# Attention and S4D kernel: score masking, output gather and several small operations moved between engines

**Trace summary.** How to read it: one execution, slowest core, us unless ns; L and a number is a source line. 1 busy time by engine, 2 the same in 40 slices (tenths; PEclk the granted TensorE clock), 3 DMA queues, 4 the chain that set the end, 5 groups by cost and what they waited for, 6 DMA issues and landing times. The chain is left out here.

```text
span 1806.4 us, 33378 instructions
## 1 busy us (share of the span) xinstructions
PE 1547.0 (86%) x11138; PEld 960.0 (53%) x11138; DVE 1384.0 (77%) x3030; ACT 844.0 (47%) x1527; POOL 920.2 (51%) x1250
## 2 busy tenths in 40 slices
PE   0559489999999999999998587999998887999997
PEld 0558234444444444444443344878887445887886
DVE  7970467777777777777763577999998778999997
ACT  7442145565555555665554454433332443333332
POOL 1540223333333333333322377888886567888885
PEclk9999689999999999999998798999999888999999
DMA  2011311111111111111110300000001000000001
GB/s 98 0 24 24 100 39 46 48 48 41 42 39 43 47 47 47 47 46 38 36 43 7 119 24 19 1 0 0 0 0 30 18 1 1 1 0 0 0 6 42
DMA packets 87186, 54.88 MB, mean 30 GB/s; under 512 B 26433, under 2 KB 85313, under 8 KB 86721
## 3 DMA queue, kind: packets, MB, share of 16 engines
q1 hardware_dynamic: 87104, 53.87, 10.8%
HBM read 18.70 MB, written 9.44 MB: 16 GB/s over the span
## 5 line engine op out<-in xcount | busy, mean ns | idle before, releaser
L596 DVE TENSOR_REDUCE mx<-fill_ps 128x2 f32<-128x1024 f32 (+3 forms) x384 | 395.2, 1043 | 108.3 <-PE fill_ps L742 74.3
L486 ACT ACTIVATE p_sb<-tile_ps 128x1024 f32<-128x1024 f32 x320 | 327.3, 1023 | 209.4 <-PE tile_ps L765 209.4
L435 POOL TENSOR_SCALAR_AFFINE_SELECT p_sb<-p_sb 128x256 f32<-128x256 f32 (+1 forms) x448 | 190.8, 442 | 448.8 <-ACT p_sb L486 448.4
L780 PE MATMUL o_ps<-p_sb,v_aug 128*32 128x512 f32 (+3 forms) x2048 | 193.9, 452 | 0.7 <-POOL p_sb L435 0.6
L1792 PE MATMUL z_ps<-fold,dft 128*128 128x128 f32 x1536 | 186.8, 278 | 5.9 <-DVE fold L1699 3.5
L1792 PEld LDWEIGHTS z_ps<-fold,dft 128*128 128x128 f32 x1536 | 176.8, 192 | 15.2 <-DVE fold L1699 12.9
L1753 PE MATMUL z_ps<-ew,xmT 128*128 128x512 f32 x256 | 150.7, 673 | 28.6 <-DVE odd L1613 17.4
L1802 PE MATMUL w_ps<-wout,yg 128*128 (+1 forms) x512 | 150.0, 393 | 11.1 <-ACT yg L1519 8.7
L1816 PE MATMUL y_ps<-idft,yc 128*128 128x128 f32 x768 | 124.6, 286 | 35.7 <-DVE yc L1676 27.5
L735 PE MATMUL fill_ps<-ks,qs 62*128 62x512 bf16 (+3 forms) x1024 | 135.4, 302 | 8.4 <-DMA ks<-parts 6.2
L765 PE MATMUL tile_ps<-qs,ks 64*128 64x512 bf16 (+3 forms) x1024 | 126.0, 304 | 12.9 <-ACT p_sb L486 12.8
(11 more groups left out here) (192 smaller groups left out, 3197.0 us busy)
## 6 DMA issues: line engine op xcount, KB each, us to landing
qs<-parts SPq DMA_DIRECT2D x96, 128.0 KB, 2.4
ks<-parts SPq DMA_DIRECT2D x96, 128.0 KB, 2.4
x_sb<-in_x SPq DMA_DIRECT2D x16, 256.0 KB, 2.8
x_scratch<-x SPq DMA_DIRECT2D x16, 256.0 KB, 2.3
kdft<-in_kdft SPq DMA_DIRECT2D x1, 2304.0 KB, 8.5
qs<-mrow SPq DMA_DIRECT2D x128, 4.0 KB
xin<-x_scratch SPq DMA_DIRECT2D x16, 128.0 KB, 2.1
xin<-x_scratch SPq DMA_DIRECT2D x32, 64.0 KB, 2.1
```

The source lines that it names most:

```text
L435: last = nc.gpsimd.affine_select(out=blk, in_=blk, compare_op=ALU.is_ge, fill=0.0, base=0, pattern=[[0, 4 if i == 4 else 2], [way, P]], ch ...
L486: nc.scalar.activation(p_sb[:, k % 2, i], tile_ps[:, :, :], ACT.Exp).then_inc(exped, 1)
L596: nc.vector.tensor_reduce(dst, src, AX.X, ALU.max).then_inc(reduced, 1)
L780: last = mm(o_ps[32 * j:32 * j + 32, i * P:S], v_aug[:, ppar, i, pk * HG + j, :], p_sb[:, pk % 2, t, b, col:col + S - i * P], start=i == 0 ...
```

**Timings so far.**

| what | value |
|---|---|
| time, median of 3 runs | 1806.86 us (1803.38 to 1810.33) |
| the profiled execution's own time, and its span | 1808.22 us, 1806.4 us |
| busy share: TensorE, VectorE, ScalarE, GpSimd | 86%, 77%, 47%, 51% |
| mean granted TensorE clock | 0.957 |
| attention, 350 to 950 us: transposes of `o_sb` on TensorE | x204, 33.0 us busy, 7.4 us idle before them |
| attention, 300 to 1000 us: VectorE normalisation `xn<-x_sb` | x52, 14.4 us busy |
| attention, 300 to 1000 us: VectorE product, 128x128, one input in PSUM | 291 ns each |
| S4D, 1330 to 1800 us: VectorE product, 128x512, one input in PSUM | 677 ns each |
| S4D, 1330 to 1800 us: VectorE `sym`, 128x256; GpSimd `fold`, 128x256 | 407 ns, 729 ns each |

**Reference program.**

```python
xn = _layernorm(x)
x = x + _L0_attn_ref(xn, ...) + _L0_ffn_ref(xn, ...)     # 16 heads of 8; causal, with ALiBi; ffn: ternary weights, relu
xn = _layernorm(x)
x = x + _L1_attn_ref(xn, ...) + _L1_ffn_ref(xn, ...)
# _L0_attn_ref
scores = jnp.einsum('bhqd,bhkd->bhqk', q, k) * scale - slopes * rel
scores = jnp.where(causal_mask, jnp.finfo(scores.dtype).min, scores)
out = jnp.einsum('bhqk,bhkd->bhqd', jax.nn.softmax(scores, axis=-1), v)
# _L1_attn_ref: four S4D layers, h = z + h
K = 2.0 * jnp.einsum('hn,hnl->hl', C, jnp.exp(dtA[:, :, None] * l)).real
y = jnp.fft.irfft(jnp.fft.rfft(z, n=2 * Lz) * jnp.fft.rfft(K, n=2 * Lz), n=2 * Lz)[..., :Lz] + z * D_skip[:, None]
out = jnp.einsum('oh,bhl->bol', W, jax.nn.gelu(y)) + bvec[None, :, None]
z = out[:, :Hh] * jax.nn.sigmoid(out[:, Hh:])
# _L1_ffn_ref: eight experts, the best one's output times its softmax gate
```

**Modification.** In attention, the identity matmuls that added the mask are gone. VectorE adds the mask (now 512 columns wide, with zeros in front) and takes the maximum in one `tensor_tensor_reduce` for each head and query block, which writes the masked scores back to PSUM: 16 instructions a unit in place of 6 `tensor_reduce`. The order of the fills is changed, and the transposed maxima go to columns that a fill of 384 leaves free, in place of `misc_ps`. V has its heads at two offsets of a 32-column block, so that two units add into one `o_ps`; copy, transposes, reciprocal and scaling come twice a slot in place of four times, and the scaling on VectorE stands a step later; so do the taking of V, of the feed-forward and of the projection. GpSimd applies the first layer norm in place of VectorE.

In the S4D turns, the second fold goes from VectorE to GpSimd. The unfolding's first step stays on VectorE but is written in place in PSUM, and its second goes from GpSimd to VectorE, with a copy of one operand by ScalarE. ScalarE makes the negated mean and the variance with epsilon in place of VectorE. One product and the gate are written in place in PSUM.

```diff
-        FILL_PLAN = ((3, (0,)), (3, (1,)), (2, (0,)), (2, (1,)), (1, (0, 1)), (0, (0, 1)))
+        FILL_PLAN = ((2, (0,)), (2, (1,)), (3, (0,)), (3, (1,)), (1, (0, 1)), (0, (0, 1)))
...
-            if pv:
+            if pv and g in (0, 2):
                 m[3].append(("o_copy", 0))
-                m[4].append(("otr", 0))
+                m[4].append(("otr", 0)), m[5].append(("o_take", 0))
...
+        peaks = fill_ps[1][0:HG * C, 0, fill_width(FILL_PLAN[1][0]):S]
...
+                def apply_norm(self, n, par):
+                    pool.wait_ge(ln_rstd, at(n, 1, 1))
+                    pool.nop(nofuse=True)
+                    for c in range(C):
+                        nc.gpsimd.tensor_scalar(xn[:, c, :], x_sb[:, par, c, :], mv[:, c, 0:1], rstd[:, c:c + 1],
+                                                ALU.subtract, ALU.mult).then_inc(ln_done, 1)
...
+                def take_peaks(self, n, g, back):
+
+                    m, k = misc_index("mrow", 0, n, g)
+                    dve.wait_ge(mrow_put, at(m, G, k + 1))
+                    if back or k >= 2:
+                        dve.wait_ge(mrow_in, at(m, 32 * G, 32 * (k - 1)))
+                    nc.vector.tensor_scalar(mrow[:, k % 2, 0, :], peaks, -1.0, None, ALU.mult).then_inc(mrow_high, 1)
+                    dve.wait_ge(mrow_high, at(m, G, k + 1))
+                    nc.vector.scalar_tensor_tensor(mrow[:, k % 2, 1, :], peaks, -1.0, mrow[:, k % 2, 0, :],
+                                                   ALU.mult, ALU.subtract).then_inc(mrow_taken, 1)
...
-                                width = fill_width(qb)
-                                if len(pairs) == 2:
-                                    src = fill_ps[idx % 2][:, :, :].rearrange("p b (a k) -> p (b a) k", a=2)[:, :, 0:width]
-                                    dst = mx[:, g % 2, :, qb]
-                                else:
-                                    src = fill_ps[idx % 2][:, :, 0:width]
-                                    dst = mx[:, g % 2, pairs[0]:HG:2, qb]
-                                nc.vector.tensor_reduce(dst, src, AX.X, ALU.max).then_inc(reduced, 1)
-                            if kind == "mrow":
-                                m, k = misc_index(kind, i, n, g)
-                                dve.wait_ge(mrow_put, at(m, G, k + 1))
-                                if back or k >= 2:
-                                    dve.wait_ge(mrow_in, at(m, 32 * G, 32 * (k - 1)))
-                                nc.vector.tensor_scalar(mrow[:, k % 2, 0, :], misc_ps[0:HG * C, 0:P], -1.0, None, ALU.mult) \
-                                    .then_inc(mrow_high, 1)
-                                dve.wait_ge(mrow_high, at(m, G, k + 1))
-                                nc.vector.scalar_tensor_tensor(mrow[:, k % 2, 1, :], misc_ps[0:HG * C, 0:P], -1.0,
-                                                               mrow[:, k % 2, 0, :], ALU.mult, ALU.subtract).then_inc(mrow_taken, 1)
-                            if kind == "otr":
-                                dve.wait_ge(otr_put, at(pm, G, pk + 1))
-                                o = misc_ps[:, :].rearrange("p (c j e) -> p c j e", c=C, j=HG)
-                                if back or pk >= 1:
-                                    dve.wait_ge(otr_taken, at(pm, G, pk))
+                                if i == 1 and (back or g > 0):
+
+                                    self.take_peaks(n, g, back)
+                                width, stride = fill_width(qb), fill_stride(qb)
+                                out = fill_ps[idx % 2]
+                                dve.nop(nofuse=True)
+                                for a, pr in enumerate(pairs):
+                                    for b in range(2):
+                                        src = out[:, b, a * stride:a * stride + width]
+                                        last = nc.vector.tensor_tensor_reduce(
+                                            src, src, mask_bf[:, qb % 2, S - width:S], 1.0, LOWEST, ALU.add, ALU.max,
+                                            mx[:, g % 2, 2 * b + pr, qb:qb + 1])
+                                last.then_inc(reduced, 1)
...
+                            if kind == "o_take":
+                                u = pk // 2
+                                dve.wait_ge(otr_put, at(pm, 2, u + 1))
+                                o = misc_ps[:, :].rearrange("p (c j e) -> p c j e", c=C, e=O_COLS)
+                                if u > 0 or not isinstance(n, int) or n > 1:
+                                    dve.wait_ge(otr_taken, at(pm, 2, u))
                                 nc.vector.reciprocal(rden[:, :, :], o[:, :, :, HD]).then_inc(rden_done, 1)
-                                dve.wait_ge(rden_done, at(pm, G, pk + 1))
-                                if pk == 0 and back:
+                                dve.wait_ge(rden_done, at(pm, 2, u + 1))
+                                if u == 0 and (not isinstance(n, int) or n > 1):
                                     dve.wait_ge(oT_put, at(pm, 1, 0))
                                 nc.vector.tensor_tensor(
-                                    o_tok[:, :, pk * HG * HD:(pk + 1) * HG * HD].rearrange("p c (j e) -> p c j e", j=HG),
-                                    o[:, :, :, 0:HD], rden[:, :, :].unsqueeze(3).to_broadcast([P, C, HG, HD]),
+                                    o_tok[:, :, u * 2 * HG * HD:(u + 1) * 2 * HG * HD].rearrange("p c (j e) -> p c j e", e=HD),
+                                    o[:, :, :, 0:HD], rden[:, :, :].unsqueeze(3).to_broadcast([P, C, 2 * HG, HD]),
                                     ALU.mult).then_inc(otr_taken, 1)
...
+                def put_peaks(self, n, g):
+
+                    m, k = misc_index("mrow", 0, n, g)
+                    pe.wait_ge(reduced, at(m, G * FILLS, (k + 1) * FILLS))
+                    nc.tensor.transpose(peaks, mx[:, k % 2].rearrange("p h c -> p (h c)"), ident[:, :]).then_inc(mrow_put, 1)
...
                             rows = slice(b * HALF_ROWS, b * HALF_ROWS + ROW_MAX)
-                            mm(out[:, b, a * stride:a * stride + width], qs[rows, par, 2 * g + pr, qb * P:(qb + 1) * P],
-                               ks[rows, par, 2 * g + pr, 0:width], start=a == 0, stop=False)
-                    for b in range(2):
-                        if len(pairs) == 2:
-                            o = out[:, b].rearrange("p (a k) -> p a k", a=2)[:, :, width - P:width]
-                            last = mm(o, ident_bf[:, :], mask_bf[:, qb % 2], start=False, stop=True)
-                        else:
-                            last = mm(out[:, b, width - P:width], ident_bf[:, :], mask_bf[:, qb % 2, 0], start=False, stop=True)
+                            last = mm(out[:, b, a * stride:a * stride + width], qs[rows, par, 2 * g + pr, qb * P:(qb + 1) * P],
+                                      ks[rows, par, 2 * g + pr, 0:width], start=True, stop=True)
                     last.then_inc(filled, 1)
...
+                                        head = 2 * HG * (pk // 2) + 2 * j + pk % 2
+                                        last = mm(o_ps[32 * j:32 * j + 32, i * P:S], v_aug[:, ppar, i, head, :],
+                                                  p_sb[:, pk % 2, t, b, col:col + S - i * P],
+                                                  start=i == 0 and pk % 2 == 0, stop=i == C - 1 and pk % 2 == 1)
...
+                    if live(k, -1):
+
+                        cur = stream(s, -1) % 2
+                        pool.wait_ge(fold1_done, at(n, 1, 2))
+                        if not (isinstance(n, int) and n < 1):
+                            pool.wait_ge(fwd_put, at(n, 1, 0))
+                        nc.gpsimd.tensor_tensor(fold2[:, cur, :, 0], fold1[:, :, 0], fold1[:, :, 1], ALU.add)
+                        nc.gpsimd.tensor_tensor(fold2[:, cur, :, 1], fold1[:, :, 0], fold1[:, :, 1], ALU.subtract).then_inc(fold2_done, 1)
                     if live(k, 2):
 
-                        pool.wait_ge(sym_done, at(n, 1, -1))
-                        y4 = yT[:, :].rearrange("p (c t) -> p c t", c=C)
-                        nc.gpsimd.tensor_tensor(y4[:, 0:2], sym[:, :, 0], sym[:, :, 1], ALU.add)
-                        nc.gpsimd.tensor_tensor(y4[:, 2:4], sym[:, :, 0], sym[:, :, 1], ALU.subtract).then_inc(yT_done, 1)
...
+                def negate(self, n, par, mv, neg, eps):
+
+                    act.wait_ge(mv, at(n, 1, 1))
+                    nc.scalar.activation(mneg[:, par], mv2[:, par, :, 0], ACT.Copy, scale=-1.0).then_inc(neg, 1)
+                    nc.scalar.activation(var2[:, par], mv2[:, par, :, 1], ACT.Identity, bias=eps_t[:, 0:1]).then_inc(eps, 1)
...
+                        act.wait_ge(sym_done, at(n, 1, -1))
+                        if not (isinstance(n, int) and n < 3):
+                            act.wait_ge(yT_done, at(n, 1, -2))
```

(78 more changed lines are left out.)

143 lines of the change are left out of this document (70 added, 73 removed).

**Effect.** Change in run time: +2.0%.

The changed kernel takes 1843.99 us (median of 4 runs, 1843.11 to 1846.84) against 1808.53 us for the kernel before in the same comparison. The ratio is 1.0204, with a 95% interval of 1.0178 to 1.0229: slower, where a gain of 6% was forecast.

The account below looks back on a forecast made before the run. TensorE was taken to bound attention, with VectorE coming near after the change, and to bound the turns once VectorE was relieved. Sum: 1807 - 75 (attention) - 38 (turns) = 1694 us, range 1640 to 1765 us.

Parts of the forecast that it names:

- slots of 41 to 42 us: Attention: expected slot length, with TensorE alone allowing about 38 us, VectorE at 38 to 42 us and two fill banks between.
- 7.7 us a slot from the mask matmuls: Attention, TensorE: time the narrow mask matmuls were said to take in each 46.4 us slot, freed by removing them.
- The price itself: Attention, VectorE: sixteen masked maxima a unit were to take 31 us a slot, against 24.7 us for the plain maxima.
- the 2 us a slot that norm and output scaling were to give back: Attention, VectorE: relief from the normalisation and half of the output scaling, about 2 us a slot.
- The turns: S4D turns: VectorE falls from 8.8 to about 6.7 us, TensorE then limits at 8.1 to 8.2 us a turn.
- -75 in attention: Attention: about 75 us saved over 16 slots, from slots of 41 to 42 us instead of 46.4 us.
- -38 in the turns: S4D turns: 0.6 us gained a turn, 38 us over 64 turns.
- a masked maximum at twice the price of a plain product: Attention, VectorE: rival with about 58 us a slot, 11 us more, kernel about 1940 us; slower was given chance 0.08.

**Why the prediction was wrong.**

**The main cause, which the prediction did not price at all, is the new order of the steps in attention.** The changed kernel takes 1844 us; with the old list of steps and every other part of the change it takes 1777 us (2.0% more and 1.6% less than the kernel before). So the order alone costs 67 us, more than the whole measured loss of 36. Two other parts were undone alone, and neither moved the kernel: with the norm back on VectorE it took 1843.9 us, with the mask back on TensorE 1841.0. Some 44 of the 67 us come from two places: when only the transposes of the normalised x and those of `o_tok` were put one step later, the kernel took 1800 us. The prediction took attention as the busier engine's time plus an allowance, slots of 41 to 42 us where 49.3 were measured (45.6 before), and did not ask, for each TensorE step that had moved, when its operand would be ready. In the changed kernel the transposes of `o_tok` come in the very step in which VectorE must first take the maxima of the last unit, finish a fill's maxima and copy V, so TensorE stands still for 1.7 us a slot; the transposes of x come one step earlier than before and wait 1.6 us for the norm. The first of these waits is not for an operand but for the shared bank `misc_ps`, which VectorE has not yet emptied: taking a result a step later gives room only if TensorE's next use of that bank is a step later too.

**It is waiting, and only in a small part the clock.** With the old list of steps TensorE's idle time fell from 10.0 to 6.3 us a slot and its busy time, which half clock would lengthen, only from 39.3 to 38.7; with the two steps moved it was 7.2 idle and 39.2 busy. TensorE's clock did fall behind the second wait: in a slot from about 400 us on, the granted clock stood at 0.50 (1.2 GHz) for about 7 us, and eight products that took 0.85 us before took 1.50. The Trainium skill, "TensorE: Matmul & The Clock Gate", section "What's actually happening", says that the throttled state is the default and that activity releases it; the trace agrees, with half clock behind a stretch in which TensorE was busy 1.80 of 4 us. But from 350 to 950 us the half clock came to 58 us, at most 2.4 us of lost work a slot (an estimate: half of 58, over 12.2 slots), and to 27 us, 1.0 a slot, with the old list. And with the mask matmuls back on TensorE it came to only 34 us, while the slots stayed at 49.5.

**The prediction let TensorE win 7.7 us a slot from the mask matmuls, with VectorE coming near it. The relief was too large, and its price was taken as harmless as long as VectorE was not full.** With the mask matmuls simply left out, the kernel before took 1760.5 us, 2.9 us a slot less, not 7.7. Part of this is that rows of busy time overlap (the matmul rows of 600 us, shape by shape, add up to 704 us, while TensorE was busy 577): its busy time fell by 5.5 us a slot, from 43.9 to 38.4. The other part is that 2.6 us of these came back as idle time, 4.3 us a slot in place of 1.7. With the mask moved to VectorE and nothing else changed, the kernel took 1807.8 us: VectorE is busy 5 us a slot longer, TensorE 5 us less, and 2.7 of the 2.9 us went back. VectorE was never full (72% before, 83% in that run), yet more than half of its added time came through as time of the slot; that TensorE and VectorE, with two fill banks, work in turn for part of every unit is the likely reason. The price itself was forecast fairly: 6.3 us a slot (31 less 24.7) against 5. The step that failed is the rule that a slot is as long as the busier engine needs, and a little more.

The Trainium skill, "VectorE: DVE Perf Modes", lists in its perf-mode tier table one speed only for `tensor_reduce`, and the same for a `tensor_tensor` with an fp32 operand in PSUM. The trace agrees: 256 more columns make a plain maximum 0.26 us longer (0.96 us at 768, 1.22 at 1024) and a masked one too (0.46 us at 256, 0.71 at 512). Both ways cover 5120 columns a unit. So the price of moving the mask is the count of instructions, 16 for 6, and not the columns.

**The norm on GpSimd was counted as a relief for VectorE, about half of the 2 us a slot that norm and output scaling were to give back.** It was worth nothing here: with the norm back on VectorE the changed kernel took 1843.9 us, the same. Whichever engine computes it, the transposes come too early for it (TensorE waits 17.6 us in 600 for GpSimd's norm and 15.1 us for VectorE's).

**The turns were right in mechanism and limit.** A turn was to fall from VectorE's 8.8 us to TensorE's 8.1 to 8.2. It fell to 8.1 us (x536 forward transforms at 24 a turn in 180 us), with TensorE busy 99%. The size was off in the sum: 25.6 us and not 38. In the steady part a turn won the 0.6 us that were forecast (from GELU to GELU 8.6 us before and 8.0 after, means of 16 turns), but each half of the stage has only some 25 such turns. In the six at its end, where the samples run out, little was won (54.2 us before and 52.1 after in the first half, 45.8 and 45.4 in the second), and from the last turn of the first half to the first of the second, where the experts stand, it took 133 us instead of 131. The term should have been taken from the turns that run full, not from all 64.

**The sum.** Forecast: -75 in attention, -38 in the turns. Measured in the profiled executions: +62 up to the last store and -26 after it. Without the new order, attention is only 11 us shorter up to the last store than before (982.2 against 993.5), and that execution was 6 us quicker than the median of its kernel; so even then the forecast of -75 was far too high. The only way to a slower kernel that the prediction named (it gave slower a chance of 0.08) was a masked maximum at twice the price of a plain product, which did not happen. Its sum for that was off as well: twice 31 us in place of 24.7, on 33.5 less 2, makes 69 us a slot and not 58. The slot before was 45.6 us by the stores and not the 46.4 that a count of matmul records gave, so its 41 to 42 us took 0.8 us a slot too much as saved.

What stays open: the two moved steps were not tried one by one, so the 44 us are not divided between them; the other 23 us of the order are not divided among the remaining moved steps (Q and K, V, feed-forward, projection, output scaling). The gather for pairs and the spare columns for the maxima were not undone alone; together with the masked maxima and the norm, and with the old list of steps, they are worth 0.2 to 0.6 us a slot (45.0 against 45.6 in the profiled executions). That TensorE and VectorE work in turn within a unit is argued from the waits and from the two runs on the mask, not shown; no run with a third fill bank was made.

**What to carry to other kernels.**

When engines walk one list of steps in order, a moved step is priced by when its operand is ready and when the shared bank was emptied, not by its busy time; list for each moved step of the fullest engine what must end just ahead of it on the others. Before work is moved off an engine that looks full, leave that work out altogether once: this gives the most that can be won (here 46 us), and the same work on the other engine gives its price (here nothing was left of them). Where several changes are joined, the order of steps deserves a run of its own, since it can hide the gain of all the others.

**What the runs showed of the hardware.**

In a loop that kept TensorE busy 80% of the time, with two waits of 1.7 and 1.6 us in each slot of 49 us, the granted clock stood at half for 58 of 600 us, in 13 stretches; the same loop busy 96% had none, and busy 86% with the old list of steps 27 us. The waits alone do not fix it: with both still there and the mask matmuls back (busy 89%) it was 34 us. A masked maximum with its result in one element a partition shows as two instructions on VectorE, of 0.3 to 0.7 us and 0.14 us, but the second overlaps the next one's start, so that the pair costs 0.24 us at 128 columns and 0.64 us at 512. A plain maximum of 1.23 us overlaps the next instruction too, by 0.09 us, so durations and distances between starts must not be compared with each other. The second fold of the transform, on VectorE, took 0.85 and 1.52 us (medians of 64) for 256 columns, both inputs in SBUF, with a shortest of 0.40; on GpSimd the same operation took 0.73 us each time, so moving it to GpSimd made it shorter. In the timeline of a turn the 1.52 us lie beside an addition of 1.27 us on GpSimd that starts with it (1245.92 and 1245.89 us); that this is the cause was not tried.
